# Graph-attention and mixture-of-experts layer on one core: expert tiles ordered in four parts, last result load halved, additions of results at other places

## The edit

The table of the late tiles has four parts in place of three: those that complete 3584 tokens are a part of their own (at most 35 tiles with all before). For it `count_middle` runs on VectorE ahead of tile step 4, and the operations that build the table work on 24 entries instead of 16. The loads of the first three quarters wait for 31 sent tiles instead of 32. The first half of the last quarter is loaded after 35 tiles, into the memory of `p_buf`; only the last 512 tokens wait for all. Both additions of the first quarter stand at step 37, the first of the second quarter ahead of step 38 instead of inside it. The closing additions wait until GpSimd has issued all scatters, not until they have landed.

```diff
-OPENED = 32
-LATE = 2 * E
+FIRST = 2 * 6 * 512 // TR + E - 1
+SECOND = 2 * 7 * 512 // TR + E - 1
+LATE = 3 * E
...
-        bounds = sb("tile_bounds", [P, 3 * E])
-        starts = sb("tile_starts", [P, 3 * E])
+        bounds = sb("tile_bounds", [P, 4 * E])
+        starts = sb("tile_starts", [P, 4 * E])
...
-        flat_ring = ring[:].rearrange("p a b c -> p (a b c)")
+        flat_p = pbuf[:].rearrange("p a b -> p (a b)")
...
-               for flat, n in ((flat_xh, 0), (flat_xh, 1), (flat_masks, 0), (flat_ring, 0))]
+               for flat, n in ((flat_xh, 0), (flat_xh, 1), (flat_masks, 0), (flat_p, 0))]
...
-        def all_sent(engine):
+        def sent_of(engine, tiles):
             for q in range(UNROLL):
-                engine.wait_ge(sent[q], 32 * ((NT - q + UNROLL - 1) // UNROLL))
+                engine.wait_ge(sent[q], 32 * ((tiles - q + UNROLL - 1) // UNROLL))
...
-            for q in range(UNROLL):
-                sp.wait_ge(sent[q], 32 * (OPENED // UNROLL))
+            sent_of(sp, FIRST)
             for n in range(3):
                 for o in range(2):
                     piece_in(sp, n, o)
             piece_out(sp, 0)
-            all_sent(sp)
-            for n in range(3, len(PIECES)):
-                piece_in(sp, n, 0)
-            piece_out(sp, 3)
+            sent_of(sp, SECOND)
+            for o in range(2):
+                piece_in(sp, 3, o)
+            sent_of(sp, NT)
+            piece_in(sp, 4, 0)
             piece_out(sp, 4)
...
             steps(pool, send, {1: (second_power,), ROWS_AT: (last_rows,)})
+            nc.gpsimd.memset(held[:, 6:7], 0.0).then_inc(all_issued, 1)
...
             piece_out(act, 1)
-            all_sent(act)
-            for n in range(3, len(PIECES)):
-                piece_in(act, n, 1)
+            sent_of(act, NT)
+            piece_in(act, 4, 1)
             piece_out(act, 2)
+            piece_out(act, 3)
...
+                tiles_to(bounds[:, 3 * E:4 * E])
+
+            def count_middle():
+
+                count_rows()
+                count_tiles(TR - 1)
+                shift_tiles()
                 tiles_to(bounds[:, 2 * E:3 * E])
...
-                own.mark(nc.vector.tensor_tensor(counts[:, 0], bounds[:, E:3 * E], bounds[:, 0:2 * E], ALU.subtract))
+                own.mark(nc.vector.tensor_tensor(counts[:, 0], bounds[:, E:4 * E], bounds[:, 0:3 * E], ALU.subtract))
                 up_to(counts[:, 0], LATE)
...
+                own.wait()
+                own.mark(nc.vector.scalar_tensor_tensor(tab[:, 0, 0:NT - EARLY], cmp_of(0, LATE, NT - EARLY)[:, 2 * E - 1], -float(E),
+                                                        tab[:, 3, 0:NT - EARLY], ALU.mult, ALU.add))
...
-                fill_table(EARLY, NT - EARLY, 3)
+                fill_table(EARLY, NT - EARLY, 0)
...
             def step(h, q):
                 info(h, q)
-                if isinstance(h, int) and UNROLL * h + q == NT - 1:
-                    add_pair(1)
...
-                       3: (lambda: post_moments(G - 1, 1),), 5: serve(22, 23, 24, 25), 6: (lambda: post_bias(G - 1, 1), last_tokens),
+                       3: (lambda: post_moments(G - 1, 1),), 4: (count_middle,), 5: serve(22, 23, 24, 25), 6: (lambda: post_bias(G - 1, 1), last_tokens),
...
-                      NT - 2: (lambda: add_pair(0),), NT - 1: (lambda: add_rows(0),)}
+                      NT - 2: (lambda: add_pair(0), lambda: add_rows(0)), NT - 1: (lambda: add_pair(1),)}
...
-            all_sent(dve)
+            dve.wait_ge(all_issued, 1)
```

More of the change, by code:

```diff
@@ L255, in build @@
         pads_known = sem("pads_known")
-        early_out = sem("early_rows_out")
+        early_out, all_issued = sem("early_rows_out"), sem("all_sends_issued")
         x_stats, x_norm_ok, xh_first, xh_ok = sem("x_stats"), sem("x_norm_ok"), sem("xh_first"), sem("xh_ok")
@@ L1135, in late_counts @@
                 own.wait()
-                own.mark(nc.vector.scalar_tensor_tensor(starts[:].rearrange("p (k e) -> p k e", k=3),
-                                                        bounds[:].rearrange("p (k e) -> p k e", k=3), float(TR),
-                                                        region0[:].unsqueeze(1).broadcast_to([P, 3, E]), ALU.mult, ALU.add))
-                own.mark(nc.vector.tensor_tensor(counts[:, 0], bounds[:, E:3 * E], bounds[:, 0:2 * E], ALU.subtract))
+                own.mark(nc.vector.scalar_tensor_tensor(starts[:].rearrange("p (k e) -> p k e", k=4),
+                                                        bounds[:].rearrange("p (k e) -> p k e", k=4), float(TR),
+                                                        region0[:].unsqueeze(1).broadcast_to([P, 4, E]), ALU.mult, ALU.add))
+                own.mark(nc.vector.tensor_tensor(counts[:, 0], bounds[:, E:4 * E], bounds[:, 0:3 * E], ALU.subtract))
                 up_to(counts[:, 0], LATE)
-                own.mark(nc.vector.tensor_tensor(counts[:, 1, 0:LATE - 1], starts[:, 1:LATE], starts[:, E:3 * E - 1], ALU.subtract))
-                own.mark(nc.vector.tensor_scalar(counts[:, 1, LATE - 1:LATE], starts[:, 3 * E - 1:3 * E], -1.0, float(PADS), ALU.mult, ALU.add))
+                own.mark(nc.vector.tensor_tensor(counts[:, 1, 0:LATE - 1], starts[:, 1:LATE], starts[:, E:4 * E - 1], ALU.subtract))
+                own.mark(nc.vector.tensor_scalar(counts[:, 1, LATE - 1:LATE], starts[:, 4 * E - 1:4 * E], -1.0, float(PADS), ALU.mult, ALU.add))
                 sum_up_to(past[:], LATE)
```

## The program it belongs to

```python
x = x + relu(softmax(where(adj > 0, leaky_relu(left[:, None] + right[None, :]), -inf)) @ layernorm(x))
xt = layernorm(x)
probs = softmax(xt @ Wr + br)                    # 8 experts
top_p, top_idx = top_k(probs, 2); weights = top_p / top_p.sum()
xe = layernorm(xt) * ln_g[e] + ln_b[e]
h = gelu(xe @ W1[e] + b1[e])                     # 128 -> 512
y = h @ W2[e] + b2[e]                            # 512 -> 128
out = x + sum over the 2 chosen experts of weights * y
```

## Where the time went without the edit

| what | value |
|---|---|
| median of 3 runs | 456.41 us (455.31 to 456.59) |
| profiled execution, its own time | 456.4 us |
| its span in the trace | 454.5 us |
| TensorE (PE) busy | 423.8 us, 93% of the span |
| VectorE (DVE) busy | 342.7 us, 75% |
| ScalarE (ACT) busy | 318.2 us, 70% |
| GpSimd (POOL) busy | 239.7 us, 53% |
| mean granted TensorE clock | 0.985 of full speed |

### One profiled run, no edit

One profiled execution on the slowest core, in us unless ns is written; L12 is line 12 of the kernel. 1 busy time (PEld: TensorE's weight loads), 2 busy tenths in 40 slices (PEclk: granted clock), 3 DMA queues, 4 the chain that ended last, 5 costly groups with the idle time before them and its releaser, 6 DMA issues.

```text
span 454.5 us, 11789 instructions
## 1 busy us (share of the span) xinstructions
PE 423.8 (93%) x3672; PEld 418.6 (92%) x3673; DVE 342.7 (75%) x1044; ACT 318.2 (70%) x614; POOL 239.7 (53%) x437
## 2 busy tenths in 40 slices
PE   3999999999999999999999999989999999999950
PEld 2889999999999999999999999989988999999950
DVE  2889979799788788788888799878877555545554
ACT  1268984973783983793983973368988998998940
POOL 4135312255255264464464464457578888766680
PEclk9999999999999999999999999999999999999985
DMA  6999999999988899979887860112254322322765
GB/s 209 400 386 386 335 369 253 376 338 383 301 280 300 266 306 313 378 202 346 276 263 275 279 216 20 47 49 66 66 140 120 102 83 84 94 76 76 242 231 196
DMA packets 62967, 103.69 MB, mean 228 GB/s; under 512 B 6464, under 2 KB 20448, under 8 KB 62912
## 3 DMA queue, kind: packets, MB, share of 16 engines
q1 hardware_dynamic: 56800, 91.49, 61.2%
q0 software_dynamic: 4848, 9.94, 6.3%
q10 hardware_dynamic: 1264, 1.57, 1.0%
HBM read 89.51 MB, written 13.48 MB: 227 GB/s over the span
## 4 chain that ended last, share of the span: by engine, by line
PE 69%; DMA 7%; ACT 5%; DVE 5%; SPq 4%; POOL 3%; issue 3%; ACTq 1%; DVEq 1%; POOLq 0%
PE psum L1319 44%; PE psum L1409 9%; PE psum L1368 7%; PE psum L1303 5%; DMA x_rows<-in_x 3%; SPq L329 2%; DMA routed_rows<-payload,slot 1%; POOL results L598 1%; PE psum L1354 1%; ACT hidden_T L764 1%; PE psum L1334 1%; SPq L333 1%; ACT tile_T_high L752 1%; DVE p_buf L1117 1%; DMA adj_ring<-results 1%
## 5 line engine op out<-in xcount | busy, mean ns | idle before, releaser
L1319 PE MATMUL psum<-x_norm_aug,p_buf 128*128 128x129 f32 x2048 | 247.2, 277 | 2.5 <-DVE p_buf L1117 2.2
L1319 PEld LDWEIGHTS psum<-x_norm_aug,p_buf 128*128 128x128 f32 x2048 | 238.0, 193 | 4.0 <-DVE p_buf L1117 3.9
L1117 DVE SCALAR_TENSOR_TENSOR p_buf<-beta_row,right_weight,psum 128x512 f32<-128x512 f32 x256 | 186.1, 743 | 24.0 <-PE psum L1319 17.2
L614 ACT ACTIVATE mask_ring<-adj_ring 128x1024 uint8<-128x1024 f32 x126 | 124.0, 1045 | 6.2 <-DMA adj_ring<-in_adj 6.2
L598 POOL DMA_INDIRECT results<-y_out,tile_dest x78 | 78.7, 1008 | 21.0 <-issue 18.0
L1409 PE MATMUL psum<-wide,hidden_T 128*128 x624 | 76.0, 275 | 0.1
L514 POOL DMA_INDIRECT routed_rows<-payload,slot x64 | 63.2, 987 | 19.3 <-issue 19.1
L1409 PEld LDWEIGHTS psum<-wide,hidden_T 128*128 128x128 f32 x624 | 72.9, 192 | 0.3 <-issue 0.3
L1368 PE MATMUL psum<-tile_T_high,w_of_tile 128*128 128x256 f32 x312 | 64.6, 290 | 0.0
L764 ACT ACTIVATE hidden_T<-psum,ln_and_b_columns 128x256 f32<-128x256 f32 x156 | 60.5, 467 | 1.3 <-issue 0.6
L1368 PEld LDWEIGHTS psum<-tile_T_high,w_of_tile 128*128 128x128 f32 x312 | 50.4, 188 | 0.0
(11 more groups left out here) (204 smaller groups left out, 423.9 us busy)
## 6 DMA issues: line engine op xcount, KB each, us to landing
adj_ring<-in_adj SPq DMA_DIRECT2D x64, 1024.0 KB, 9.1
tile_rows<-routed_rows SPq DMA_DIRECT2D x39, 130.0 KB
wide<-in_L_gnn_context SPq DMA_DIRECT2D x8, 512.0 KB, 9.0
x_rows<-in_x SPq DMA_DIRECT2D x4, 512.0 KB, 12.4
wide<-in_L_ffn_W SPq DMA_DIRECT2D x1, 2048.0 KB, 14.9
x_norm_aug<-results SPq DMA_DIRECT2D x4, 512.0 KB, 6.8
left_row<-left_rows SPq DMA_DIRECT2D x7, 256.0 KB, 8.2
results<-y_out,tile_dest POOLq DMA_INDIRECT x78
```

Source lines behind the costliest of these rows:

```text
L614: last = nc.scalar.activation(mring[:, n % RING, at], ring[:, n % RING, at], ACT.Sign)
L1117: nc.vector.scalar_tensor_tensor(pbuf[:, b % DEEP], beta_row[:, g % 2], wv[:, b:b + 1], turned_mask(b), ALU.max, ALU.mult).then_inc(masked, 1)
L1319: last = nc.tensor.matmul(at, pbuf[:, b % DEEP, i * P:(i + 1) * P], xh[:, b], start=(b == 0 and i % 2 == 0), stop=(b == NB - 1), skip_grou ...
```

## Expected

The prediction took TensorE without slack behind VectorE's serial table steps, then a chain of last scatters, loads and additions, as the bound; -2.3 + 0.3 + 1.7, about -0.3 us, gave 456.1 us, range 454.2 to 457.8.

## Timing with the edit

Change in run time: +0.49%.

The changed kernel takes 459.19 us (median of 4 runs, 458.58 to 459.60), the one before 456.27 beside it: a ratio of 1.0049, with a 95% interval of 1.0028 to 1.0070. It is slower by 1.3 to 3.2 us. The ratio is the one on record, of the fast runs, and not the quotient of the two medians (1.0064). The profiled execution took 458.58 us, with a span of 456.7 against 454.5 us. The same kernel differs by more than a microsecond from one set of runs to another (the kernel before took 457.74 us, the median of 31 runs, beside the first four experiments), so runs are compared by their ratio to the kernel before in the same set, and stretches inside a trace are measured from a point inside it.

What follows compares the result with a forecast made beforehand.

Steps and rivals of the forecast that it cites:

- the likely direction: Whole kernel: next to no change, within 0.3%, had chance 0.46; faster by over 0.3% had 0.32, slower 0.22.
- The table: VectorE, tile steps 9 to 11: 1.9 us of longer operations, making TensorE stand still about 1.7 us, never given back.
- The count ahead of step 4: Risk on the slower side: the count lands on a full VectorE; with blocked scatters, about 458.2 us together.
- The additions: Last tiles: the first quarter's two additions in a row hold back VectorE and GpSimd, costing 0.3 us.
- the unlikely way: Additions block the scatters for a whole addition; together with the count on a full VectorE, about 458.2 us.
- The end: After TensorE is done: smaller last load and two additions moved into the wait take some 2.3 us off the path.
- The other microsecond: Last load at the end: with 512 tokens less it lands about a microsecond earlier, estimated from 3.8 us for twice the bytes.

Runs made afterwards that it cites:

- the first four experiments: Against the kernel before: longer table alone 1.0033; additions alone moved 1.0022; changed kernel with additions put back 1.0012, or replaced by one-input reductions 0.9987.

## Afterwards

### Why the prediction was wrong

The forecast was 456.1 us, next to no change, within 454.2 to 457.8; the kernel took 459.19 us against 456.27, a ratio of 1.0049 by the runs (1.0028 to 1.0070), and the likely direction was missed. The forecast added three terms: a gain at the end of 2.3 us, a loss of 0.3 us by the new order of additions, and a loss of 1.7 us by the longer table. The trace shows -1.28, +1.62 and +1.78 us.

**The main cause** of the outcome is that the longer table and the new places of the additions each cost 1.6 to 1.8 us on the path, and the shorter last load returns only 1.3; the additions do so by holding GpSimd's scatters. With the table alone changed, the kernel took 1.0033 times the time of before (1.5 us); with the additions alone moved, 1.0022 (1.0 us); with everything but the additions changed, 1.0012; with all, 1.0049.

**The table, right.** The forecast took VectorE as serial in tile steps 9 to 11 and TensorE as without slack behind it. TensorE stood still for 1.42 us at the very tile that was named, and the shift, 1.70 us there and 1.78 us at the last tile, was never given back. That the size came out at the 1.7 us forecast is in part luck: the longer operations came to about 2.2 us and not 1.9, and some 0.35 us of that was taken up by idle time of VectorE in the two steps ahead. The count ahead of step 4, named as a risk, cost nothing: TensorE is level to 0.1 us with before until the reductions.

**The additions, the step that failed most.** The forecast saw that two additions in a row hold back VectorE and GpSimd, and priced it at 0.3 us ("I take 0.3 us for it"), from rows that show only how long an addition takes; the term measured 1.62 us. The additions hold GpSimd's scatters, which are the chain that ends last. In these traces a GpSimd operation that starts during such an addition does not end before it: the small one ended 0.03 to 0.05 us after the addition, a scatter 0.82 to 0.85 us after, so the cost depends on which operation meets which addition. Before, the first quarter's second addition started 0.3 us after a scatter and left it at 0.98 us; back to back with the first addition it stood ahead of that scatter, which then took 1.92 us. All such delays together grew by 1.62 us. With the additions put back to their old places and the rest of the change kept, that stretch took 11.15 us, as before (11.16), instead of 12.78. With one-input reductions of the same length at the same places, the scatters took 0.95 to 0.99 us and the kernel 0.9987 times the time of before. The forecast did name a scatter blocked for a whole addition, but as the unlikely way, and put it at 458.2 us together with the count, which cost nothing. The rows for a better size were in the trace of before: the small GpSimd operation took 1.14 us there under one addition and 0.19 us for the tile before, with no addition beside it.

**The end, half right.** Two of the four closing additions fell away, as forecast (1.4 us). The other microsecond, "I expect it to land about a microsecond earlier", did not come. The step read the 3.8 us of before as the time of both loads of 512 tokens. But each load has its own semaphore, and the first addition waited only for the first of them, 0.5 MB; the second half arrived while that one was added, as its addition at 450.63 us did not wait. The new last load is the same 0.5 MB, and it took 3.86 us. With the overlapping stores held back it still took 3.60 us, so competition with them explains some 0.3 us of it. The Trainium skill, page DMA: Bandwidth & Descriptors, section Anatomy of one DMA, gives a DMA that GpSimd issues a fixed part of about 2.0 us beside its bytes; an estimate from that page's formula is 3.2 us for 0.5 MB, and the 3.60 us of this load, issued from other queues, are a little above it. The trace does not bear out the formula's split: the bytes moved for about 2.3 us, against an estimate of 1.2 us by the formula.

**The range.** It left 1.7 us above the forecast. Two of the three terms erred in the same direction, by 1.3 and 1.0 us, and that is more.

### What to carry to other kernels

Where GpSimd issues the transfers that end last, put VectorE operations with two SBUF inputs, and casts, behind those issues or right after one has begun (an addition that began 0.30 us into a scatter cost it nothing), and price the overlap operation by operation instead of by VectorE's busy time. Before crediting a smaller last transfer, look at which semaphore the first consumer waits for: if the transfer was already split, the wait was for one part all along. Work that is added to an engine on which the next stage waits without a gap costs most of its length there, however idle that engine is on average (1.7 of 2.2 us here, with VectorE 75% busy).

### What the runs showed of the hardware that was not expected

A plain fp32 addition of VectorE with both inputs in SBUF lengthens a GpSimd indirect DMA's issue, from 0.98 us to as much as 1.92; a reduction of the same length (1.21 us) leaves it at 0.95 to 0.99. A one-input cast of 128x512 (0.43 us) lengthens it too, to 1.19 us, and an addition with one input in PSUM (0.42 us) leaves it at 0.95. Which one starts first matters: an addition that started 0.30 us after a scatter at 433.25 us lengthened neither (0.98 us for the scatter, 1.22 for the addition), whereas a scatter that started 0.16 us after the start of an addition ended 0.85 us after the addition did (436.94 against 436.09 us).

The Trainium skill, page SBUF - State Buffer, section Who interferes with whom, reports a probe in which such two-input operations did not stall a DMA; for these indirect scatters the 1.92 us show that they do. That the scatter reads its row numbers from SBUF may be why, but no run here shows it.
